# A spare matrix product ahead of every fourth channel of a 64-tap filter

## Chip, cores and metric
One Trainium2 chip (trn2), one core. The metric is device microseconds of one execution of the whole program; a lower time is better.

## What is computed
Two layers of a small language-model tower over 4 sequences of 512 tokens with 256 features: a token embedding, a delta-rule attention layer, a product-key expert layer, a state-space layer (SSM) and a mixture of experts (MoE). The part that matters here lies in the attention layer, which filters its values `v` along time with a filter of 64 taps of its own for each of 256 channels (4 heads of 64), beside a short one of 5 taps:

```python
v_in = _short_conv(hidden_states @ v_w.T, v_cw)
v_direct = v_in.reshape(b, l, H, DV)
local_short = _fir_conv(v_direct, fir_short_w)   # 5 taps
local_long = _fir_conv(v_direct, fir_long_w)     # 64 taps
...
o = p[..., 0:1] * local_short + p[..., 1:2] * local_long + p[..., 2:3] * delta_out + p[..., 3:4] * v_direct
```

## The kernel before
The sequences are worked one after another; each round has four stages (attention, product keys, SSM, MoE). The order of work of each engine is written out by hand, one function an engine and a stage, with semaphores between the engines. A round ends with a meeting of all engines, after which SyncE clears the semaphores (L2201) and the next attention stage begins. What the next sequence needs ahead of its attention (projections, short convolutions, normalisation, the long filter) is threaded into the product-key, SSM and MoE stages of the round before; for the first sequence it stands by itself in `first_head_tensor` and its like.

The long filter is shared out. Channels 128 to 255 are done on VectorE, tap by tap (`long_taps`, L870). Channels 0 to 127 are done on TensorE in two halves of 64 channels, `long_fir(pe, 0)` and `long_fir(pe, 1)`. A channel is one product: stationary is its 128 x 64 Toeplitz matrix (`toep`, loaded by `load_toep`, L663), moving are 8 columns (the windows of the sequence). All 64 channels of a half go side by side into PSUM bank 6; the last one raises `fir_ps`, upon which ScalarE copies the bank out (`fir_windows`, L783) and SyncE loads the next half's matrices. A product in f32 shows in the trace as two passes, each with a weight load (PEld) and a matmul (PE), so one call of `long_fir` is 128 passes.

There are 8 calls: two in the first head, and two in each of the first three rounds. `long_fir(pe, 0)` stands in the SSM stage, behind the product with `w_C` (L1740: 16 rows, 512 columns) and ahead of that with `w_out` (L1747), whose result VectorE adds to the hidden state (`add_hidden`, L1358) before it is normalised for the MoE stage. `long_fir(pe, 1)` stands in the MoE stage, behind the small products of the routing (L1842 to L1851) and ahead of the second shared expert's first matrix (`first(1)`, L1821), the bias product (L1860, awaited by VectorE at L1956) and the experts' second matrices (L1831, awaited at L1965), with which the round ends. In the first head the two calls stand around the six transposes of `unit_turn_tensor` (L799), and `gram_tensor` (L820) comes after them.

In the MoE stage of these rounds TensorE's queue is written as follows:

```python
if ahead:
    long_fir(pe, 1)
pe.wait_ge(S["e1_ready"], FC)
first(1)
```

Of the kernel before, what the change touches and what calls it, by code (L numbers as in the profile page):

```python
# [16 lines left out]
P = 128  # L17
# [89 lines left out]
def build(nc, ins, out):  # L107
    ctx = ExitStack()
    with ctx:
        def sb(name, shape, dt=F32):  # L110
            return ctx.enter_context(nc.sbuf_tensor(name, shape, dt))
# [4 lines left out]
        B = [ctx.enter_context(nc.psum_tensor(f"bank{i}", [P, 512], F32)) for i in range(8)]  # L116


        w_qkv = sb("w_qkv", [P, 3, KD, D])
# [647 lines left out]
        def long_fir(pe, q):  # L767

            pe.wait_ge(toep_in[q], 16)
            pe.wait_ge(S["window_ready"], 4)  # L770
            if q:
                pe.wait_ge(S["unitT_ready"], 6)
            for c in range(64):
                last = nc.tensor.matmul(B[6][0:64, c * 8:(c + 1) * 8], toep[:, c, :],  # L774
                                        win[:, :, 64 * q + c], start=True, stop=True)
            last.then_inc(S["fir_ps"], 1)
# [113 lines left out]
        def first_head_tensor(pe):  # L890
            pe.wait_ge(S["ln_out"], NT)
            turn_tensor(pe, xn, 0, 0, 1)
            turned(pe, 0)
            for n in range(6):
                qkv_tensor(pe, n)
            beta_tensor(pe)
            pe.wait_ge(S["pre_ready"], 6)
            pe.wait_ge(S["beta_ready"], 1)
            for n in range(6):
                tok_tensor(pe, n)  # L900
            for n in range(4):
                window_tensor(pe, n)
            long_fir(pe, 0)
            for n in range(6):
                unit_turn_tensor(pe, n)
            long_fir(pe, 1)
            for n in range(4):
                gram_tensor(pe, n)
# [800 lines left out]
        def ssm_tensor(pe, ahead):  # L1709
# [32 lines left out]
            if ahead:  # L1742
                long_fir(pe, 0)
# [650 lines left out]
```

## Time and profile before

| | us |
|---|---|
| median of 3 runs | 2507.46 |
| lowest and highest run | 2500.61, 2509.11 |
| the profiled execution: its time | 2503.68 |
| its span in the trace | 2501.9 |
| mean granted TensorE clock | 0.838 of full |

Engines: PE is TensorE's matmuls, PEld its weight loads, DVE VectorE, ACT ScalarE, POOL GpSimd, SP SyncE. The granted clock has two levels here: 1.00 is 2.4 GHz and 0.50 is 1.2 GHz. Busy times of TensorE count the whole duration of a pipelined instruction, so a busy engine is not one at its peak. Names are the program's own with numbers left out; nearly every working tile is a part of one large `arena`, and PSUM banks are `bank`.

### The profile page before, as it was taken

To read this page: it belongs to the slowest core of one execution; us is meant where nothing else is said; L and a number is where in the kernel's file an instruction comes from. 1 tells how busy PE (TensorE), PEld (TensorE's weight loads), DVE (VectorE), ACT (ScalarE), POOL (GpSimd) and SP (SyncE) were. 2 spreads that over 40 slices of the span, in tenths; PEclk is the share of its full clock that TensorE was granted. 3 is DMA by queue.
4 is the path that set the end of the run, shared out by engine and by line. 5 is a ranking of instruction groups with operands and counts; after the bars stand their busy time and mean duration, and the time that the engine had idled before them with its cause. 6 is when DMAs were issued, how large, how long until landed. Compare 5 with 4: busy or idle time off the path is not lost. (4 is left out here: it accounts for less than half of the span.)

```text
span 2501.9 us, 36201 instructions
## 1 busy us (share of the span) xinstructions
PE 1952.7 (78%) x12904; PEld 1449.6 (58%) x12904; DVE 1722.8 (69%) x5726; ACT 572.6 (23%) x1023; POOL 414.3 (17%) x336
## 2 busy tenths in 40 slices
PE   5788691999885927998958549999775298689996
PEld 4684341867772416766924248668432285478886
DVE  3686799988655999975748999857379992312221
ACT  2342230032332310122423200224222001112221
POOL 2052000001540000005500000045000000324443
PEclk9688795896896967978969859888878598889998
DMA  8301011022010101220001010410001100078886
GB/s 198 61 1 21 13 47 67 2 68 58 12 20 0 55 5 69 57 46 35 11 10 39 22 68 2 94 42 1 9 26 34 68 2 34 34 195 215 214 215 154
DMA packets 158516, 145.35 MB, mean 58 GB/s; under 512 B 102238, under 2 KB 133698, under 8 KB 156242
## 3 DMA queue, kind: packets, MB, share of 16 engines
q1 hardware_dynamic: 114514, 74.24, 11.3%
q10 hardware_dynamic: 26752, 49.89, 6.3%
q0 software_dynamic: 17088, 19.10, 4.6%
q8 instruction: 95, 1.56, 0.3%
q14 instruction: 67, 0.55, 0.1%
HBM read 120.84 MB, written 24.46 MB: 58 GB/s over the span
## 5 line engine op out<-in xcount | busy, mean ns | idle before, releaser
L1977 POOL DMA_INDIRECT rows_d<-xn,slot_u x48 | 48.3, 1006 | 1598.0 <-DVE slot_u L1946 1584.5
L1654 PE MATMUL bank<-arena 128*128 128x256 f32 x1024 | 250.3, 394 | 0.0
L1628 PE MATMUL bank<-xT,arena 128*128 128x512 f32 x512 | 225.7, 593 | 2.3 <-ACT arena L642 2.3
L1669 PE MATMUL bank<-arena 128*128 128x32 f16 x4096 | 157.3, 192 | 68.4 <-DVE arena L1546 68.4
L1654 PEld LDWEIGHTS bank<-arena 128*128 128x128 f32 x1024 | 191.9, 195 | 23.2
L1669 PEld LDWEIGHTS bank<-arena 128*128 128x128 f16 x4096 | 152.8, 118 | 87.1 <-DVE arena L1546 62.6
L2128 DVE TENSOR_SCALAR arena<-bank,arena 128x256 f32<-128x256 f32 x76 | 37.8, 540 | 217.3 <-PE bank L2070 217.3
L1370 POOL TENSOR_TENSOR arena<-arena,level_mask 128x512 f32<-128x512 f32 x96 | 137.6, 1438 | 225.7 <-SPq L2201 127.2
L870 DVE SCALAR_TENSOR_TENSOR arena<-arena,long_w 128x512 f32<-128x512 f32 x248 | 172.8, 770 | 0.0
L1628 PEld LDWEIGHTS bank<-xT,arena 128*128 128x128 f32 x512 | 96.8, 190 | 121.4 <-issue 113.4
L1637 PE MATMUL bank<-ident,arena 128*128 128x128 f32 x48 | 12.2, 428 | 185.8 <-DVE arena L1514 106.4
L1543 DVE TENSOR_TENSOR arena<-arena,iota_x 128x2048 f16<-128x2048 f16 x128 | 155.9, 1218 | 0.0
L2181 POOL DMA_INDIRECT sum_d<-arena x76 | 118.6, 1560 | 190.2 <-DVE arena L2128 123.2
L2049 PE MATMUL bank<-arena 128*128 128x256 f32 x608 | 139.6, 383 | 0.0
L2070 PE MATMUL bank<-arena 128*128 128x256 f32 x608 | 137.5, 379 | 1.2 <-DVE arena L2128 1.2
L2070 PEld LDWEIGHTS bank<-arena 128*128 128x128 f32 x608 | 115.4, 190 | 17.2 <-issue 1.6
L2049 PEld LDWEIGHTS bank<-arena 128*128 128x128 f32 x608 | 114.2, 193 | 14.4
L2093 ACT ACTIVATE arena<-bank,arena 128x256 f32<-128x256 f32 x152 | 63.7, 470 | 255.1 <-PE bank L2049 255.1
L1637 PEld LDWEIGHTS bank<-ident,arena 128*128 128x128 f32 x48 | 9.1, 221 | 190.6 <-DVE arena L1514 108.0
L1588 ACT ACTIVATE arena<-bank 128x512 f32<-128x512 f32 x128 | 76.4, 597 | 150.8 <-PE bank L1628 150.8
L960 PE MATMUL bank<-arena 128*128 128x128 f32 x768 | 108.2, 288 | 3.1 <-ACT arena L1139 3.1
L774 PEld LDWEIGHTS bank<-arena 128*64 128x64 f32 x1024 | 95.9, 202 | 13.9 <-DMA arena<-in_fir_long 7.2
(361 smaller groups left out, 3801.0 us busy)
## 6 DMA issues: line engine op xcount, KB each, us to landing
arena<-in_W ACTq DMA_DIRECT2D x76, 512.0 KB, 4.2
arena<-in_fir_long SPq DMA_DIRECT2D x8, 2048.0 KB, 11.3
arena<-in_downT SPq DMA_DIRECT2D x64, 256.0 KB, 2.6
arena<-in_up SPq DMA_DIRECT2D x16, 1024.0 KB, 8.3
arena<-rows_d ACTq DMA_DIRECT2D x38, 256.0 KB, 3.8
arena<-in_W SPq DMA_DIRECT2D x8, 1024.0 KB, 8.0
rows_d<-arena SPq DMA_DIRECT2D x15, 256.0 KB, 4.6
arena<-in_wq SPq DMA_DIRECT2D x1, 2048.0 KB, 8.3
```

Source lines behind the costliest of these rows:

```text
L774: last = nc.tensor.matmul(B[6][0:64, c * 8:(c + 1) * 8], toep[:, c, :], win[:, :, 64 * q + c], start=True, stop=True)
L870: v.step(V.scalar_tensor_tensor(acc, x, w, acc, ALU.mult, ALU.add))
L960: last = nc.tensor.matmul(B[4 + t % 2][:, h * P:(h + 1) * P], L_T[:, t, h, :], T_m[:, t, h, :], start=True, stop=True)
L1370: nc.gpsimd.tensor_tensor(L_T[:, t], M_T[:, t], spread(level_mask[:, lv, :], 1, H), ALU.mult)\
L1543: v.step(V.tensor_tensor(hx, beside(entT_x[:, tt], P), spread(iota_x[:, :, :], 1, GROUPS), ALU.is_equal))
L1588: nc.scalar.activation(grid[:, n, :], B[n % 2][:, :], ACT.Gelu).then_inc(S["down_act"], 1)
L1628: last = nc.tensor.matmul(B[n % 2][:, :], tab_d[:, (n // 2) % 2, n % 2, k, :], xT[:, k, :], start=(k == 0), stop=(k == KD - 1))
L1654: last = nc.tensor.matmul(B[6 + t % 2][:, 0:D], grid[:, j, t * P:(t + 1) * P], tab_u[:, j, :], start=(j == 0), stop=(j == XC - 1))
L1669: last = nc.tensor.matmul(B[n % 4][:, t * YC:(t + 1) * YC], hx[:, t // SIDE, :, t % SIDE], hw[:, i, t // SIDE, :, t % SIDE], start=(i == 0 ...
L2049: last = nc.tensor.matmul(bank[:, (c % 2) * TILE:(c % 2 + 1) * TILE], r_w1[:, p, k, c * P:(c + 1) * P], r_xT[:, p, k, :], start=(k == 0), ...
L2070: last = nc.tensor.matmul(B[7][:, h * D:(h + 1) * D], r_h[:, p, k, h * P:(h + 1) * P], r_w2[:, p, k, :], start=(k == 0), stop=(k == FC - 1))
L2181: nc.gpsimd.indirect_dma_start(sum_d, bass.IndirectOffsetOnAxis(ap=r_marks[:, p, h, 1:2], axis=0), r_y[:, p, h, :], None, compute_op=ALU.a ...
```

## The change
Inside `long_fir`, ahead of channels 0, 4, 8 and so on to 60, one more product is issued. Its stationary operand is a 128 x 128 piece of the query weights and its moving operand 128 columns of the key weights, both in f32 and both loaded since the start of the program. It writes into bank 1 in the first half and bank 7 in the second; nothing reads what it writes, it raises no semaphore and waits for none of its own. The filter's own products are the same. That is 16 spare products a call and 128 in the program; the last round has no call.

```diff
             if q:
                 pe.wait_ge(S["unitT_ready"], 6)
+
             for c in range(64):
+                if c % 4 == 0:
+                    nc.tensor.matmul(B[(1, 7)[q]][:, 0:P], w_qkv[:, 0, 0, 0:P], w_qkv[:, 1, 0, 0:P], start=True, stop=True)
                 last = nc.tensor.matmul(B[6][0:64, c * 8:(c + 1) * 8], toep[:, c, :],
                                         win[:, :, 64 * q + c], start=True, stop=True)
```

## Rows read from the trace of the kernel before

**Rows 1.** The page: the span, busy times, and the clock in 40 slices.
```profile
span 2501.9 us, 36201 instructions
PE 1952.7 (78%) x12904; PEld 1449.6 (58%) x12904; DVE 1722.8 (69%) x5726; ACT 572.6 (23%) x1023; POOL 414.3 (17%) x336
PEclk9688795896896967978969859888878598889998
```

**Rows 2.** Timeline of TensorE: calls of the filter (start, us, engine, line, count).
```profile
82.64 10.68 PE L774 MATMUL bank<-arena 128*64 128x8 f32 x128 [0.77 <-ACT arena L764]
104.73 13.82 PE L774 MATMUL bank<-arena 128*64 128x8 f32 x128 [6.98 <-DMA arena<-in_fir_long]
565.80 13.82 PE L774 MATMUL bank<-arena 128*64 128x8 f32 x128
608.05 10.54 PE L774 MATMUL bank<-arena 128*64 128x8 f32 x128
1084.74 13.82 PE L774 MATMUL bank<-arena 128*64 128x8 f32 x128
1126.90 10.55 PE L774 MATMUL bank<-arena 128*64 128x8 f32 x128
1644.51 9.56 PE L774 MATMUL bank<-arena 128*64 128x8 f32 x128
```

**Rows 3.** Stretches around the filter's call in the first SSM stage.
```profile
core 0: us, PE busy (x) PEld busy (x) DVE busy (x) ACT busy (x) POOL busy (x), PEclk, DMA share, GB/s
564.30:565.80 1.50, 1.50 (x2) 0.00 (x1) 1.50 (x1) 0.00 (x0) 0.00 (x0) 0.50 0.00 0
565.80:579.60 13.80, 13.80 (x130) 13.78 (x129) 13.63 (x20) 0.00 (x0) 0.00 (x0) 0.50 0.00 1
579.60:584.70 5.10, 5.10 (x13) 4.11 (x13) 5.10 (x9) 0.73 (x2) 0.00 (x0) 0.50 0.99 182
584.70:588.90 4.20, 4.20 (x21) 3.66 (x21) 4.13 (x8) 0.00 (x0) 0.00 (x0) 1.00 1.35 218
```

**Rows 4.** Stretches around the call in the first MoE stage; the third MoE stage.
```profile
608.05:612.00 3.95, 3.95 (x69) 3.95 (x68) 3.75 (x13) 0.58 (x2) 2.04 (x2) 1.00 0.10 37
612.00:618.60 6.60, 6.60 (x65) 6.58 (x63) 6.60 (x11) 0.00 (x0) 5.08 (x5) 0.50 0.26 101
618.60:622.30 3.70, 3.70 (x5) 1.63 (x6) 3.67 (x7) 0.73 (x2) 2.94 (x3) 0.50 0.27 107
...
1644.50:1649.80 5.30, 5.30 (x91) 5.29 (x91) 5.09 (x15) 0.59 (x2) 2.96 (x3) 0.99 0.13 53
```

**Rows 5.** Stretches of the first head: both calls, and what lies between.
```profile
82.64:86.40 3.76, 3.76 (x65) 3.76 (x66) 2.30 (x2) 1.38 (x2) 0.00 (x0) 1.00 0.02 4
93.30:96.60 3.30, 3.30 (x17) 3.10 (x17) 3.30 (x6) 2.33 (x5) 0.00 (x0) 0.50 0.78 156
104.70:118.60 13.90, 13.87 (x129) 13.85 (x129) 7.76 (x12) 0.01 (x1) 0.00 (x0) 0.50 0.00 1
118.60:124.00 5.40, 5.40 (x32) 5.40 (x32) 0.00 (x0) 2.48 (x5) 0.00 (x0) 0.50 0.00 0
```

**Rows 6.** Two groups by form (count, busy us, mean ns): filter and transposes at full clock.
```profile
L774 PE MATMUL bank<-arena 128*64 128x8 f32 x66 | 4.0, 203 | 0.0
L799 PE MATMUL bank<-ident,arena 128*128 128x128 f32 x24 | 2.8, 273 | 0.0
```

**Rows 7.** Timeline and its group by form: transposes at the lower clock.
```profile
93.25 3.52 PE L799 MATMUL bank<-ident,arena 128*128 128x128 f32 x15
...
L799 PE MATMUL bank<-ident,arena 128*128 128x128 f32 x15 | 3.5, 428 | 0.0
```

**Rows 8.** Timeline: who waits behind the calls, and the end of the round.
```profile
589.31 0.69 DVE L1358 TENSOR_TENSOR hid<-hid,bank 128x512 f32<-128x512 f32 x1 [0.24 <-PE bank L1747]
628.60 0.69 DVE L1956 TENSOR_TENSOR hid<-hid,bank 128x512 f32<-128x512 f32 x1 [5.63 <-PE bank L1860]
646.95 0.42 DVE L1965 TENSOR_TENSOR hid<-bank,hid 128x256 f32<-128x256 f32 x1 [1.30 <-PE bank L1831]
125.09 0.69 DVE L1204 TENSOR_TENSOR arena<-arena,level_mask 128x512 f32<-128x512 f32 x1 [12.63 <-SPq L2201]
```

**Rows 9.** Stretches with thinner work of TensorE, and the clock after them.
```profile
591.60:595.00 3.40, 1.39 (x11) 0.91 (x9) 3.18 (x10) 2.47 (x6) 0.00 (x0) 1.00 0.00 0
595.00:598.40 3.40, 3.18 (x15) 3.18 (x16) 2.51 (x4) 1.45 (x2) 0.00 (x0) 0.50 0.00 0
```

## The prediction
> **What bounds the kernel now.** I read the page first [rows 1]: TensorE is the busiest engine (78% of the span), and its granted clock swings between slices. Since the change only adds work to TensorE's queue, two questions decide: does TensorE set the end of the stages in which the filter stands, and at which clock does the filter run?
>
> The timeline of TensorE gives the calls [rows 2]. They come in two kinds. Four take 13.82 us each: the second of the first head and the one in each of three SSM stages (two of these are shown; the third is the same). The other four take 10.68, 10.54, 10.55 and 9.56 us: the first of the first head and the three of the MoE stages.
>
> The stretches say why. In the SSM stage the clock is at 0.50 (1.2 GHz) already 1.5 us ahead of the call, and stays there through all 13.8 us of it, though TensorE is busy throughout [rows 3]. In the MoE stage the call begins at 1.00 (2.4 GHz), falls to 0.50 after 3.95 us, and leaves the work behind it another 3.70 us at 0.50 [rows 4]. The first head has one call of either kind: 3.76 us at full clock and then half, and one at half clock from its first pass on, after a wait of 6.98 us for a DMA [rows 2, 5]. So the filter's products (8 columns behind a load of 64) keep the engine occupied and let its clock fall.
>
> The waits then show that TensorE sets the end. In the SSM stage VectorE waits 0.24 us for the second half of `w_out`'s product, so there is that much slack at most [rows 8]. In the MoE stage it waits 5.63 us for the bias product behind the filter, and goes on waiting for the experts' products up to its last addition, with which the round ends [rows 8]. In the first head it idles 12.63 us until the filter, the Gram products and the meeting of engines are over [rows 8]. What is added to a call is added to the span, microsecond for microsecond.
>
> **What a pass costs.** A filter pass at full clock: 66 of them are busy 4.0 us and the last one lasts 203 ns, so (3.95 - 0.20) / 65 = 58 ns [rows 4, 6]. At half clock: (13.82 - 0.25) / 127 = 107 ns [rows 2] (0.25 us being what one lasts). What sets this is the load of 64 columns, since the 8 columns are far shorter. A pass of 128 stationary and 128 moving columns in f32 at full clock: the transposes take (2.78 - 0.27) / 23 = 109 ns (their busy time 2.8 us, mean 273 ns) [rows 6]. At half clock (3.52 - 0.43) / 14 = 221 ns [rows 7]; twice the 107 ns of half the columns gives 213 ns, which I take.
>
> A spare product is two passes. Its first load cannot hide behind the 8 columns ahead of it: one 128-column load. Its first product covers its second load, and its second product covers the next filter load, which would have cost one filter pass. So it adds three times the large pass less one small one: 3 x 109 - 58 = 269 ns at full clock, 3 x 213 - 107 = 532 ns at half.
>
> The trace of before has no such mixture, so I bound this from both sides. If all its loads hid behind products, two large passes would be left: 218 and 426 ns. If no load hid, four: 436 and 852 ns. I take the middle one, as the transposes' rate of 109 ns shows load and product overlapping, while nothing is long enough to cover the first load.
>
> **The clock.** A group of four channels with its spare takes 8 x 58 + 269 = 733 ns at full clock, 8 x 107 + 532 = 1388 ns at half. Do the spares change the clock? No row has this mixture, so the neighbours decide. Above it lie the dense products of `w_out`, after which the clock rose from 0.50 to 1.00 at 584.70 [rows 3]. Below it lies the bare filter, in which it fell. Between them is the stretch 591.60 to 595.00, large transposes and then idle time, busy 1.39 of 3.40 us; behind it the clock stood at 0.50 [rows 9]. In the mixture the spare's two products stream for 218 of 733 ns, and the rest is small passes that by themselves let the clock fall. It resembles that stretch more than the dense one, so I take the clock to fall as before, at the same time into the call. Where a call begins at half clock the spares are spread twice as thin, and I expect no rise at all.
>
> The Trainium skill, page "TensorE: Matmul & The Clock Gate", section "Why this matters for your kernels", has another rule: keep TensorE continuously busy, with no idle gaps between bursts of matmuls, and the full clock is kept. This trace disagrees: in the filter TensorE is busy 13.80 of 13.80 us at 0.50 [rows 3]. By that rule the bare filter would need no spare, and the change would cost 16 x 0.269 = 4.3 us a call at full clock, 34 us in all. What of it can still hold here is the third of the rivals.
>
> **The sum.** Four calls that begin at half clock (three SSM, one first head): 16 x 0.532 = 8.5 us each, 34.0 us. Three calls of the MoE stages: with the part at full clock as long as before, 3.95 us, 3.95 / 0.733 = 5.4 groups are done in it, and 10.6 are left at 1.388 us = 14.7 us; 18.7 us in place of 10.54, +8.1 us. The part of the third one at full clock is 5.3 us: 7.2 groups, 8.8 left, 17.5 in place of 9.56, +7.9 [rows 2, 4]. Together 24.1 us. The first call of the first head: 3.76 us at full clock, 5.1 groups, 10.9 left: 18.9 in place of 10.68, +8.2 us [rows 2, 5]; the load of the second half's matrices is issued only when it ends, so the second call starts that much later. Nothing hides these but the 0.24 us at L1358, thrice, under 1 us. Sum: 34.0 + 24.1 + 8.2 = 66.3 us, less 0.7 = 65.6.
>
> The profiled execution took 2503.68 us (its span 2501.9 and 1.8 around it), so the changed one would take 2569.3. The median of the runs is 3.8 us above the profiled execution; I go about halfway, to 2571, that is from a base of 2505.4, which the rivals start from too.
>
> **Rivals.**
> 1. *The clock falls one step later* in the four calls that begin at full clock, after about 7.4 us (twice what it was): 10.1 groups done, 5.9 left, 15.6 us, +5.1 us each. 34 + 20 = 54 us, 2560 us. For it: the mixture is denser than the bare filter. Against: the fall at 595.00.
> 2. *The clock holds in these four.* A call takes 16 x 0.733 = 11.7 us, +1.2; in the MoE stages the 3.70 us at 0.50 behind it run at full clock, -1.85 [rows 4]. The first head gets nothing, since the transposes behind it end ahead of a DMA wait. 34.0 + 3 x (1.2 - 1.85) + 1.0 = 33 us: 2538. The spares are then too thin only at the lower clock. For it: large products with full rows come at every 0.73 us; against: the stretch before 595.00.
> 3. *The clock also rises in the calls that begin at half clock*: the end on the other side. Say it rises after 3.3 us, as with the transposes at 93.30 [rows 5]: 2.4 groups, then 13.6 x 0.733 = 10.0, 13.3 us in place of 13.82; and the 5.10 us at 0.50 behind it [rows 3] (5.40 in the first head [rows 5]) halve. That is -0.5 - 2.6 = -3.1 us a call, -12; with rival 2's -1 in the others -13, 2492. It decides from the point at which the mixture at half clock raises the clock inside the call. Against it: 532 of 1388 ns is all that the spare has there.
> 4. *The delay is taken up by others in the SSM stage*, VectorE's 20 taps being as long as the filter: -26 us, 2545. Against: 0.24 us of slack.
> 5. *No load hides at all*: a group takes 8 x 58 + 436 = 900 ns at full and 8 x 107 + 852 = 1708 ns at half clock; +13.6 us for the SSM kind, for the MoE kind 3.95 us for 4.4 groups and 11.6 x 1.708 = 19.8, +13.2. 107 us, 2612. Against: the transposes' 109 ns.
>
> **Chances and range.** Forecast 0.62, rival 1 0.09, rival 2 0.16, rival 3 0.07, rival 4 0.03, rival 5 0.03. The forecast's own range is 2555 to 2583: below, all loads hidden (16 x 0.426 = 6.8 us in calls at half clock throughout; in the others groups of 0.682 and 1.282 us, 17.0 us, +6.5; 53 us); above, the phase in which the clock falls, some 1.7 us a call either way, and the spread of the runs. The whole range reaches to rivals 2 and 4: 2536 to 2583. A measurement here tells 0.3% (7.5 us) from no change: slower 0.92, faster 0.07, within 0.01.
>
> **What would show it.** 256 more passes on TensorE, all inside the filter's calls; calls of the SSM stages at 22.3 us with the clock 0.50 throughout; calls of the MoE stages near 18.7 us with a fall inside; VectorE's waits at L1358 and L1956 grown by some 8 us each. The prediction is wrong if the MoE calls stay at 1.00 to their end (near 11.7 us), if any SSM call shows 1.00, or if a group at half clock is far from 1.39 us.

## The result, and the profile after

The changed kernel takes 2614.48 us (median of 4 runs, 2613.46 to 2617.55) against 2504.56 of the kernel before in the same comparison: a ratio of 1.044, interval 1.0425 to 1.0456. That is 110 us slower where 66 were forecast, and it lies above the range given. The direction was right, the size was not.

The page of the profile after answers to [rows 1]: the span is 110.7 us longer, VectorE's busy time nearly the same.

```profile
span 2612.6 us, 36713 instructions
PE 2062.6 (79%) x13160; PEld 1528.5 (59%) x13160; DVE 1725.9 (66%) x5726; ACT 573.2 (22%) x1023; POOL 413.3 (16%) x336
PEclk9569796896797976977887959868969589779998
```

The 256 passes of the spare products are there. Lines of the file after are 3 higher from the filter's product on: it is L777 now (L774 before), the spare L776, `w_out` L1750, VectorE's additions L1361 and L1959. The stretches of the calls (length, busy times of PE, PEld, DVE, ACT and POOL with counts, then the clock) answer to [rows 3 to 5]:

```profile
594.67:621.62 26.95, 26.95 (x162) 22.97 (x161) 21.60 (x31) 0.00 (x0) 0.00 (x0) 0.50 0.00 1
650.36:654.60 4.24, 4.24 (x45) 3.55 (x43) 4.03 (x13) 0.68 (x2) 2.09 (x3) 1.00 0.10 35
654.60:674.10 19.50, 19.50 (x120) 16.74 (x119) 10.75 (x17) 0.00 (x0) 15.02 (x15) 0.50 0.20 75
674.10:677.80 3.70, 3.70 (x5) 1.64 (x6) 0.00 (x0) 0.73 (x2) 2.92 (x3) 0.50 0.02 1
...
83.83:87.98 4.15, 4.15 (x42) 3.58 (x42) 2.65 (x3) 1.38 (x2) 0.00 (x0) 1.00 0.00 0
87.98:107.74 19.76, 19.76 (x121) 16.79 (x121) 19.76 (x30) 0.00 (x0) 0.00 (x0) 0.50 0.00 1
120.41:147.36 26.95, 26.95 (x161) 22.97 (x161) 0.00 (x0) 0.00 (x0) 0.00 (x0) 0.50 0.00 1
```

The clock does what it did before: the SSM call at 0.50 throughout, the MoE call 4.24 us at 1.00 (3.95 before) and then 0.50 through its end and 3.70 us beyond. But the calls are 26.95 us long (22.3 were forecast) and 23.74 us (18.7 forecast). The eight calls together last 203.0 us against 96.6 [rows 2]: 106.4 of the 110.7 us lie inside them. The remaining 4.3 us are spread over the stretches between calls, the start and the end, none of which changed by more than 1.9 us.

VectorE takes the delay where it was expected, answering to [rows 8]: 0.24 us of waiting have become 11.75 and 1.91, and 5.63 have become 19.07.

```profile
628.20 0.69 DVE L1361 TENSOR_TENSOR hid<-hid,bank 128x512 f32<-128x512 f32 x1 [11.75 <-PE bank L1750]
...
631.58 0.69 DVE L1361 TENSOR_TENSOR hid<-hid,bank 128x512 f32<-128x512 f32 x1 [1.91 <-PE bank L1750]
...
684.45 0.69 DVE L1959 TENSOR_TENSOR hid<-hid,bank 128x512 f32<-128x512 f32 x1 [19.07 <-PE bank L1863]
```

So the question is the price of one spare product. TensorE's matmuls and weight loads (PEld) in the SSM call, in order of time, show a group and the beginning of the next:

```profile
597.85 0.25 PE L777 MATMUL bank<-arena 128*64 128x8 f32 x1
598.03 0.80 PE L776 MATMUL bank<-w_qkv 128*128 128x128 f32 x2
598.76 1.02 PE L777 MATMUL bank<-arena 128*64 128x8 f32 x8
599.71 0.80 PE L776 MATMUL bank<-w_qkv 128*128 128x128 f32 x2
...
598.03 0.50 PEld L776 LDWEIGHTS bank<-w_qkv 128*128 128x128 f32 x2
598.76 0.93 PEld L777 LDWEIGHTS bank<-arena 128*64 128x64 f32 x8 [0.23 <-issue]
```

A group of four channels takes 599.71 - 598.03 = 1.68 us, not 1.39; with the filter's 8 x 107 ns taken off, a spare costs 0.82 us, not 0.53. The place of the loads says why. The filter's last product ahead of the spare ends at 598.10 and the spare's first load starts at 598.03, 0.07 us earlier. The spare's second product ends at 598.83 and the filter's next load starts at 598.76, again 0.07 us earlier. Both loads wait until TensorE has all but emptied (the ends of products are modelled in these traces, so the 0.07 us is no exact figure). Within the spare, by contrast, its second load runs beside its first product: both loads are done 0.50 us after the first began, when the first product is still under way.

At full clock, in the second MoE stage:

```profile
1197.15 0.32 PE L777 MATMUL bank<-arena 128*64 128x8 f32 x3
1197.40 0.49 PE L776 MATMUL bank<-w_qkv 128*128 128x128 f32 x2
1197.82 0.63 PE L777 MATMUL bank<-arena 128*64 128x8 f32 x8
1198.38 0.38 PE L776 MATMUL bank<-w_qkv 128*128 128x128 f32 x1
```

Here a group takes 0.98 us (0.73 forecast), a spare 0.51. That is above the upper bound of the prediction, 0.436. At full clock the emptying weighs more: the rate of passes doubles with the clock (107 and 58 ns a filter pass), but the length of one filter product, which is what has to be waited for, hardly shortens (254 ns at half, 203 at full clock [rows 6]).

### The profile page after: what moved, and what is told of

The parts are those of the page before. It is cut to its first block and busy times, and to the rows that moved or that the text cites. A ratio compares the mean times of both kernels' runs of the same rounds, so it can differ in the third digit from the quotient of the medians.

```text
span 2612.6 us, 36713 instructions
## 1 busy us (share of the span) xinstructions
PE 2062.6 (79%) x13160; PEld 1528.5 (59%) x13160; DVE 1725.9 (66%) x5726; ACT 573.2 (22%) x1023; POOL 413.3 (16%) x336
## 5 line engine op out<-in xcount | busy, mean ns | idle before, releaser
L777 PEld LDWEIGHTS bank<-arena 128*64 128x64 f32 x1024 | 112.7, 211 | 26.8 <-issue 24.7
L777 PE MATMUL bank<-arena 128*64 128x8 f32 x1024 | 124.7, 250 | 0.0
```

## The experiments

Each diff below is against the changed kernel, and from the spares in the MoE calls alone on against the run that it builds on; `...` marks what is left out. The first five ask what the emptying comes from. The theory after the result, A: TensorE empties itself whenever the number of stationary columns changes. The rivals are B, that a load never hides beside a product in such a mixture (the prediction's rival 5, whose 2612 us was the measured time), and C, that the change of PSUM bank empties it.

**Pairs.** The same 16 spares, two at a time:

```diff
-                if c % 4 == 0:
-                    nc.tensor.matmul(B[(1, 7)[q]][:, 0:P], ...)
+                if c % 8 == 0:
+                    for _ in range(2):
+                        nc.tensor.matmul(B[(1, 7)[q]][:, 0:P], ...)
```

> The same 16 spare products a call, but two of them one behind the other ahead of every eighth channel: half as many changes between the filter's 64-column weights and the spare's 128-column ones. Theory A (TensorE empties itself at each change of width, and within the spare loads and products overlap): a call at half clock is 8 x (512 + 3 x 214 + 205 + 15 x 107) ns = 23.7 us in place of 26.95, a MoE call 20.5 in place of 23.74, the whole near 2588 us. Theory B (no load of a spare hides behind anything, wherever it stands): calls unchanged at 26.9 and 23.7 us, the whole near 2614.

Measured 2587.62 us; the calls 23.75 us (SSM) and 20.36 us (first MoE). TensorE's timeline shows a pair with its 16 filter passes in 600.25 - 597.29 = 2.96 us:

```profile
597.29 1.22 PE L777 MATMUL bank<-w_qkv 128*128 128x128 f32 x4
598.45 1.88 PE L778 MATMUL bank<-arena 128*64 128x8 f32 x16
600.25 0.58 PE L777 MATMUL bank<-w_qkv 128*128 128x128 f32 x1
```

The number of loads and products is the same, only the changes of width are halved, and 27 of the 110 us are gone. B falls.

**The filter's width.** The spare with 64 stationary columns in place of 128:

```diff
-                    nc.tensor.matmul(B[(1, 7)[q]][:, 0:P], w_qkv[:, 0, 0, 0:P], ...)
+                    nc.tensor.matmul(B[(1, 7)[q]][0:64, 0:P], w_qkv[:, 0, 0, 0:64], ...)
```

> The spare product has 64 stationary columns as the filter has, and still 128 moving ones; bank, place and number are as in the change. Theory A (change of width): no emptying, a group of four channels at half clock is 8 x 107 + 2 x 213 = 1282 ns, the SSM calls 20.5 us; MoE calls 16.9 us if the clock falls as in the change, the whole near 2561; if the clock holds to the end of them, 10.9 us each and the work behind them at full clock, near 2532. Theory B (no load hides): a group 1494 ns, SSM calls 23.9 us, near 2590. Theory C (TensorE empties itself when the PSUM bank changes): a group 1572 ns, 25.2 us, near 2600.

Measured 2532.89 us. The stretches are the SSM call, the MoE call, the work behind it, and the first call of the first head in two parts:

```profile
581.34:601.99 20.65, 20.65 (x162) 20.63 (x161) 20.48 (x30) 0.00 (x0) 0.00 (x0) 0.50 0.00 1
630.33:641.45 11.12, 11.12 (x162) 11.10 (x161) 10.91 (x24) 0.58 (x2) 7.54 (x8) 1.00 0.20 79
641.45:645.10 3.65, 3.65 (x10) 1.74 (x10) 3.62 (x6) 1.42 (x3) 2.73 (x4) 1.00 0.24 92
82.18:84.70 2.52, 2.52 (x37) 2.52 (x37) 1.06 (x2) 1.38 (x2) 0.00 (x0) 1.00 0.00 0
84.70:100.50 15.80, 15.80 (x128) 15.78 (x126) 15.77 (x22) 0.00 (x0) 0.00 (x0) 0.50 0.00 1
```

No emptying: 20.65 us where A said 20.5. The change and this run differ in the spare's stationary columns (128 or 64) and in what goes with them, the PSUM partitions written, so one of these is the cause. And a second thing: the same moving columns now come closer together, and the clock stays at 1.00 through the MoE calls of all three rounds and the work behind them. That the one brings the other was not tested by itself. In the first head it fell all the same, 2.5 us into the call, and the SSM calls did not rise from 0.50.

**The filter's bank.** 128 stationary columns as in the change, but into bank 6:

```diff
-                    nc.tensor.matmul(B[(1, 7)[q]][:, 0:P], w_qkv[:, 0, 0, 0:P], w_qkv[:, 1, 0, 0:P], ...)
+                    n = min(P, 512 - c * 8)
+                    nc.tensor.matmul(B[6][:, c * 8:c * 8 + n], w_qkv[:, 0, 0, 0:P], w_qkv[:, 1, 0, 0:n], ...)
```

> The spare product writes into the filter's own bank 6, at the columns of channels not yet computed (which then overwrite it; 96, 64 and 32 columns for the last three spares), width as in the change. Theory A (width): calls as in the change, SSM 26.6 to 26.9 us, the whole near 2612. Theory C (change of bank): no emptying, a group 1388 ns, SSM calls 22.2 us, the whole near 2577.

Measured 2613.65 us, SSM calls 26.63. The bank does not matter; C falls.

**Thin spares.** 128 stationary columns, 8 moving:

```diff
-                    nc.tensor.matmul(B[(1, 7)[q]][:, 0:P], w_qkv[:, 0, 0, 0:P], w_qkv[:, 1, 0, 0:P], ...)
+                    nc.tensor.matmul(B[(1, 7)[q]][:, 0:8], w_qkv[:, 0, 0, 0:P], w_qkv[:, 1, 0, 0:8], ...)
```

> The spare product keeps its 128 stationary columns but moves only 8 columns: it leaves the two loads and the changes of width. Theory A: a group at half clock 312 + 213 + 205 + 7 x 107 = 1480 ns, SSM calls 23.6 us, MoE calls 20.8, the whole near 2589. Theory B (loads and products merely follow each other): 8 x 107 + 2 x 213 + 2 x 13 = 1308 ns, SSM calls 20.9 us, the whole near 2569.

Measured 2587.61 us, SSM calls 23.75, a group 1.48 us (599.26 - 597.78):

```profile
597.78 0.60 PE L776 MATMUL bank<-w_qkv 128*128 128x8 f32 x2
598.31 1.02 PE L777 MATMUL bank<-arena 128*64 128x8 f32 x8
599.26 0.60 PE L776 MATMUL bank<-w_qkv 128*128 128x8 f32 x2
```

A sixteenth of the moving columns, and three quarters of the added time remain (83 of 110 us): the spare's price is mostly not its moving columns.

**Narrower than the filter.** 32 stationary columns:

```diff
-                    nc.tensor.matmul(B[(1, 7)[q]][:, 0:P], w_qkv[:, 0, 0, 0:P], ...)
+                    nc.tensor.matmul(B[(1, 7)[q]][0:32, 0:P], w_qkv[:, 0, 0, 0:32], ...)
```

> The spare product has 32 stationary columns, fewer than the filter's 64; 128 moving columns, place and number as in the change. Theory A (any change of width empties TensorE): a group at half clock (512 - 160) + 213 + 205 + 7 x 107 = 1517 ns, SSM calls 24.3 us, MoE calls 21.4, the whole near 2594 us. Theory A2 (only 128 columns beside 64 do it, or only a wider load after a narrower one): a group 1230 to 1330 ns, SSM calls 19.7 to 21.3 us, the whole 2530 to 2565.

Measured 2585.96 us; the group is 1.52 us (605.95 - 604.43) and SSM calls 24.39, as A said. The eight calls add up to 183.3 us, where A has 182.8; the whole is 8 us under its number outside them, 1.9 to 2.0 us of it between the two calls of the first and of the third round each, the rest in small parts whose cause I did not follow. A change in either direction between 32 and 64 empties TensorE, and the smaller load does not make up for it: 1.52 us a group against 1.28 with 64 columns.

```profile
604.43 0.64 PE L776 MATMUL bank<-w_qkv 128*32 128x128 f32 x2
605.00 1.02 PE L777 MATMUL bank<-arena 128*64 128x8 f32 x8
605.95 0.64 PE L776 MATMUL bank<-w_qkv 128*32 128x128 f32 x2
```

**One burst.** This and the next four ask what the spares can do for the clock. Here they stand all 16 of a call, 64 columns wide, ahead of channel 0:

```diff
-                if c % 4 == 0:
-                    nc.tensor.matmul(...)
+                if c == 0:
+                    for _ in range(16):
+                        nc.tensor.matmul(B[(1, 7)[q]][0:64, 0:P], w_qkv[:, 0, 0, 0:64], w_qkv[:, 1, 0, 0:P], start=True, stop=True)
```

> All 16 spare products of a call, with 64 stationary columns, stand one behind the other ahead of channel 0. Theory 'dense work raises the clock': in the SSM calls it rises inside the burst, after 16 to 32 of its passes, the filter's passes then run some 4 us at 1.00 before it falls again, a call about 15.5 us in place of 13.82 before; MoE calls 3.5 + 10.5 = 14.0 us; the whole near 2525. If the clock doesn't rise in calls that begin at half clock: SSM calls 6.8 + 13.8 = 20.6 us, the whole near 2546.

Measured 2519.96 us. The first SSM call, in three stretches, and the second one whole:

```profile
567.84:572.80 4.96, 4.96 (x25) 4.96 (x25) 4.86 (x7) 0.00 (x0) 0.00 (x0) 0.50 0.00 0
572.80:579.60 6.80, 6.80 (x111) 6.80 (x110) 6.73 (x11) 0.00 (x0) 0.00 (x0) 1.00 0.01 2
579.60:582.70 3.10, 3.10 (x32) 3.08 (x30) 3.10 (x5) 0.00 (x0) 0.00 (x0) 0.50 0.00 0
1089.80:1107.50 17.70, 17.70 (x162) 17.68 (x161) 17.53 (x26) 0.00 (x0) 0.00 (x0) 0.60 0.00 1
```

Dense spares raise the clock inside a call that begins at half; scattered ones don't. But 14.87 us is still more than the bare filter's 13.82, and the second round's call takes 17.72 us: its mean clock is 0.60, against 1.00 for 6.80 of 14.87 us in the first. Why the rise was shorter there stays open.

**Narrow spares in the MoE calls alone.** The spares with 64 stationary columns, one ahead of every fourth channel:

```diff
-        def long_fir(pe, q):
+        def long_fir(pe, q, spare=False):
...
-                if c % 4 == 0:
+                if spare and c % 4 == 0:
...
-                long_fir(pe, 1)
+                long_fir(pe, 1, spare=True)
```

> Spare products with 64 stationary columns ahead of every fourth channel, but only in the three calls of the MoE stages; none elsewhere. With the clock held, each call 11.1 us in place of 10.5, 10.5 and 9.6, and the first 3.4 to 3.7 us of the shared expert behind it at full clock (-1.85): 2.7 - 5.5 = about -3 us, near 2501.8, within 0.3% of before. The rival, that the clock falls in these calls now that the rest is as before: 17 us each, +20 us, near 2525.

Measured 2502.14 us (10 runs) against 2503.64: ratio 0.9992, interval 0.9983 to 1.0002. The clock holds and the calls are 11.12 us; it is worth no measurable time.

**Full rows for `w_C`.** Besides, `w_C` padded with zero rows and spares in the SSM calls:

```diff
-        w_C = sb("w_C", [DS, DI])
+        w_C = sb("w_C", [P, DI])
...
-        states = a.take(T, parts=DS)
+        states = a.take(T)
...
+            v.step(V.memset(states, 0.0))
             dve.wait_ge(S["state_ps"], 1)
...
-                long_fir(pe, 0)
+                long_fir(pe, 0, spare=True)
...
+    z["W_CT"] = np.concatenate([z["W_CT"], np.zeros((P - DS, DI), np.float32)])
```

> As the run with spares in the MoE calls alone, and besides: w_C is padded to 128 rows with zero rows (same columns, same result; the states' tile is cleared on VectorE once a round), and the narrow spares stand in the SSM calls too. Theory: the clock falls ahead of the SSM call because the product with w_C has 16 rows; with 128 it stays at 1.00 through w_C, the call (11.1 us in place of 13.82) and w_out; but VectorE's 20 taps then end last, so the whole gains little: 2497 to 2501. Rival: the rows don't matter, the clock is 0.50 ahead of the call as before, and the call takes 20.65 us: near 2522.

Measured 2498.0 us (one run). The stretches of the product with `w_C` (L1743), the call and `w_out`:

```profile
560.78:564.31 3.53, 3.53 (x9) 1.33 (x8) 1.13 (x2) 2.10 (x3) 0.00 (x0) 1.00 0.00 0
564.31:575.44 11.13, 11.13 (x162) 11.11 (x161) 10.96 (x14) 0.00 (x0) 0.00 (x0) 1.00 0.01 1
575.44:582.50 7.06, 7.06 (x34) 6.18 (x35) 7.06 (x12) 0.73 (x2) 0.00 (x0) 1.00 1.07 194
```

All at full clock where [rows 3] had 0.50, and where the run with the same spares in all calls but 16 rows in `w_C` had 0.50 too (the stretch 581.34:601.99 above). The same 512 columns through 16 rows let the clock fall, through 128 rows they do not. `w_out` is done at 582.5, but VectorE adds its result only at 587.04, behind its own 20 taps.

**The taps moved.** `TAP_CHUNKS` is where VectorE's 64 taps are cut into stretches:

```diff
-        TAP_CHUNKS = (22, 42, 46, 64)
+        TAP_CHUNKS = (22, 36, 40, 64)
```

> As the run with w_C padded to 128 rows and narrow spares in the SSM and MoE calls, and besides 6 of VectorE's 64 taps move from the SSM stage (20 taps to 14) to the last stretch of the MoE stage (18 to 24), where it waited 5.6 us for TensorE. If VectorE's taps were what ended last behind the SSM call, the addition at L1361 comes 4 us earlier in three rounds: 2498 - 12 = 2486 us, faster than both kernels. Rival: the last stretch of taps then ends after the bias product and takes the gain back, or the clock does: 2494 to 2500.

Measured 2486.93 us (6 runs) against 2507.89: ratio 0.9923, interval 0.991 to 0.9935. It is 0.8% faster than the kernel before, by the amount expected: L1361 runs at 582.25 where the run before had it at 587.04.

```profile
587.04 0.69 DVE L1361 TENSOR_TENSOR hid<-hid,bank 128x512 f32<-128x512 f32 x1
...
582.25 0.69 DVE L1361 TENSOR_TENSOR hid<-hid,bank 128x512 f32<-128x512 f32 x1
```

**The same without spares.** `spare=True` taken out of both calls.

> The same kernel without any spare product: w_C padded and the taps moved. What the narrow spares are worth by themselves: each call 0.6 us shorter than 11.1, but 3.5 us of the work behind it at half clock, so 1.2 us a call longer, 6 calls: 2493 us beside 2486. If the padded w_C and the taps alone carry the gain, both give the same within 0.1%.

Measured 2486.68 us, ratio 0.9922 (0.991 to 0.9935): the same. The padded `w_C` and the moved taps together carry the whole gain. What the taps alone would bring was not run; in the kernel before VectorE's second addition waited 0.24 us for TensorE already [rows 8], so it could be little there. My 7 us for the spares did not come. Two stretches of either, the gate's product (L1818) and `w_out`, show one place where it went. With spares (the second line is the gate's):

```profile
574.60:581.30 6.70, 6.70 (x32) 5.92 (x32) 6.70 (x11) 0.73 (x2) 0.00 (x0) 1.00 0.98 182
590.30:593.70 3.40, 3.35 (x16) 3.35 (x16) 1.53 (x3) 1.29 (x2) 0.00 (x0) 0.50 0.02 5
```

Without:

```profile
575.40:584.50 9.10, 9.10 (x32) 7.67 (x32) 8.59 (x14) 0.73 (x2) 0.00 (x0) 0.74 1.11 194
590.80:592.60 1.80, 1.76 (x16) 1.76 (x16) 1.80 (x4) 1.28 (x1) 0.00 (x0) 1.00 0.00 0
```

With spares `w_out` is 2.4 us shorter, TensorE then idles longer for VectorE's normalisation (3.37 against 1.50 us), and the gate's product runs at half clock, 1.6 us longer. Whether this recurs in all rounds I did not follow.

## Why the prediction was wrong

**TensorE sets the end: right.** 106.4 us were added inside the calls and 110.7 to the span. VectorE's waits grew in both stages.

**The clock: right for this mixture.** No rise in the SSM calls, a fall after 4.2 us in the MoE calls. Rivals 1, 2 and 3 did not occur, nor did rival 4: the delay passed through the SSM stages too.

**The price of a spare: wrong, and this made the miss.** The failing step is "Its first product covers its second load, and its second product covers the next filter load, which would have cost one filter pass. So it adds three times the large pass less one small one: 3 x 109 - 58 = 269 ns at full clock, 3 x 213 - 107 = 532 ns at half." Its first half holds: pairs show that loads hide behind products of the same width. Its second half fails: the next filter load has 64 columns, not 128, and starts only 0.07 us before the spare's last product ends. The same holds for the spare's first load, for which I had counted its own length but not the emptying ahead of it. Measured, the terms are 514 and 824 ns. With 824 in place of 532 in the sum, a call at half clock gains 13.2 us (measured 13.13) and four of them 53 in place of 34 us.

**The bounds: too narrow at full clock.** I had built them from loads and products laid end to end, 436 ns at most. A product that must be waited for costs its whole length, 203 ns and more, and so the emptied case lies above "no load hides". At half clock the 824 ns lie inside the bounds (426 to 852), but the range had left the upper bound out: it reached down to the case that all loads hide, and up only by the phase of the clock. The case that none hides stood apart as rival 5, at 0.03, though the prediction says itself that the trace of before has no such mixture.

**Rival 5 had the right time for a wrong reason.** Its 2612 us is close to 2614, since two emptyings at half clock cost about as much as the loads it left uncovered (1.68 us a group against its 1.71). Pairs, where it says 2614, took 2588.

**The row was there.** Behind the filter's call in the SSM stage of the kernel before stands just such a change, from 64 to 128 columns (matmuls, then loads):

```profile
579.05 0.57 PE L774 MATMUL bank<-arena 128*64 128x8 f32 x4
579.55 1.22 PE L1747 MATMUL bank<-w_out,arena 128*128 128x256 f32 x2
...
579.55 0.93 PEld L1747 LDWEIGHTS bank<-w_out,arena 128*128 128x128 f32 x3
```

The last filter product ends at 579.62 and the load starts at 579.55: 0.07 us again. The first head's rows show it too: the first call ends at 82.64 + 10.68 = 93.32 [rows 2], and the 128-column transposes start at 93.25 [rows 7]. I took rates from uniform stretches alone and built the mixture from them.

## What to carry to other kernels

Price an inserted instruction at its seams, from a row in which the two kinds stand next to each other, not from the rates of each kind by itself. Work added to keep TensorE's clock up should have as many stationary columns as the work around it, and it pays only where the engine behind it can take the result earlier. When the clock has already fallen ahead of a stretch, look at what stands before it: here a product with 16 of 128 rows, which full rows mended without costing TensorE time (its eight matmuls last 4.44 us before, partly at half clock, and 3.60 us with full rows).

## What the runs showed of the hardware

- In the changed kernel and in the run with 32 columns a weight load starts only 0.07 us before the last product in flight ends where the number of columns changes from 64 to 128, 128 to 64, 64 to 32 or 32 to 64; with equal numbers it runs beside the products. The price of one spare with its two changes was 824 ns at half and 514 ns at full clock, against 427 ns at half for the same moving columns without a change (1.28 us a group, 20.65 us a call).
- The PSUM bank has no part in it (26.63 against 26.95 us a call, with 96, 64 and 32 columns in the last three spares).
- A different number of columns is not the whole rule, so theory A is too wide. In the kernel before, the first load of 84 columns (L572) starts at 292.31, though the last product with 128 columns (L1608) ends only at 291.45 + 1.45 = 292.90. In the changed kernel's MoE calls the first spare's load of 128 columns starts at 650.25, though the last transpose with 16 columns (L1854) ends at 650.53. Neither waits. Yet from another product with 16 columns (L1732, which ends at 556.49 in the kernel before) to a load with 128 (L751, 556.42) it is 0.07 us again. What tells these cases apart was not tested.

```profile
291.45 1.45 PE L1608 MATMUL bank<-w_sim,xT 128*128 128x512 f32 x3
292.31 0.12 PEld L572 LDWEIGHTS bank<-ident,arena 128*84 128x84 f32 x1 [0.24 <-issue]
...
650.04 0.49 PE L1854 MATMUL bank<-ident,arena 128*16 128x128 f32 x3
650.25 0.30 PEld L776 LDWEIGHTS bank<-w_qkv 128*128 128x128 f32 x2
```

- A change of rows can look the same: in the kernel before the last product with 128 rows ends at 561.50 and the 16-row load starts at 561.43. But from 84 rows (L582, ends at 296.05) to 128 (L1628, load at 295.67) there is no such wait. This was seen, not tested.

```profile
560.48 1.02 PE L758 MATMUL bank<-arena,flips 128*128 128x512 f32 x2
...
561.43 0.29 PEld L1740 LDWEIGHTS bank<-arena,w_C 16*128 16x128 f32 x2 [0.76 <-issue]
```

- The Trainium skill, page "TensorE: Matmul & The Clock Gate", section "Part 3: Packing small matmuls — row/col tiling", says that weight loads overlap with matmuls in flight only when their row groups differ. The measurement differs: here all rows are the same 128, and loads overlap when the columns match (transposes at 109 ns a pass, of which a product alone lasts 273 [rows 6]); what stopped them in the experiments was the change between 128, 64 and 32 columns.
- The clock follows the rows in use too: 512-column products with 16 rows were followed by 0.50, the same with 128 rows by 1.00. And with scattered spares of 64 columns the clock stayed at 1.00 in all three MoE calls, while with the change's, the same moving columns but emptyings between, it did not.
